# Decay arguments as two 15-row products in two row tiles, with the mask replaced by a relu pass

**Trace summary.** The page is one execution under the profiler, slowest core; times in us unless marked ns, Lnnn a source line. Parts: engine busy times, 40 slices in busy tenths (PEclk is TensorE's granted clock), DMA queues, the critical chain, the costliest instruction groups (busy, mean ns, idle before and its releaser), DMA issues. The chain is left out here.

```text
span 1392.9 us, 20564 instructions
## 1 busy us (share of the span) xinstructions
PE 1219.8 (88%) x6550; PEld 743.3 (53%) x6550; DVE 883.6 (63%) x1608; ACT 476.3 (34%) x1033; POOL 484.3 (35%) x414
## 2 busy tenths in 40 slices
PE   5889998989989899999898527999999999999950
PEld 2366665666666666666574325444444444444420
DVE  3779768697587874976776484444444444444437
ACT  1245534444445443444443113222222222222210
POOL 6031331333413233134143222444444444444420
PEclk9999999999999989999999756999999999999985
DMA  9542322332224312322210197968898998955548
GB/s 333 167 155 63 108 59 65 103 108 74 74 71 115 108 38 87 86 88 61 86 46 25 38 361 280 342 141 248 249 359 225 312 290 235 291 95 93 95 102 330
DMA packets 96741, 216.14 MB, mean 155 GB/s; under 512 B 18420, under 2 KB 43252, under 8 KB 91636
## 3 DMA queue, kind: packets, MB, share of 16 engines
q1 hardware_dynamic: 71192, 159.61, 34.0%
q0 software_dynamic: 18848, 46.02, 15.5%
q10 hardware_dynamic: 6592, 9.13, 1.9%
HBM read 168.26 MB, written 46.47 MB: 154 GB/s over the span
## 5 line engine op out<-in xcount | busy, mean ns | idle before, releaser
L1646 PE MATMUL bank<-wr,xT 128*128 x672 | 303.1, 594 | 0.2 <-issue 0.2
L525 PE MATMUL bank<-hT,wring 128*128 128x256 f32 x1152 | 269.6, 384 | 1.7 <-ACT hT L674 1.7
L525 PEld LDWEIGHTS bank<-hT,wring 128*128 128x128 f32 x1152 | 214.4, 192 | 42.6 <-issue 17.6
L1604 POOL DMA_INDIRECT acc_d<-yo,idx x82 | 130.1, 1587 | 242.2 <-DVE yo L1735 237.9
L1646 PEld LDWEIGHTS bank<-wr,xT 128*128 128x128 f32 x672 | 128.1, 191 | 160.2 <-issue 160.2
L1713 DVE TENSOR_TENSOR gu<-bank,br 128x512 f32<-128x512 f32 x84 | 58.1, 692 | 220.4 <-PE bank L1646 220.4
L1157 DVE TENSOR_TENSOR M<-M,cbm 128x1024 f32<-128x1024 f32 x128 | 190.0, 1487 | 10.5 <-ACT M L750 10.3
L750 ACT ACTIVATE M<-bank 128x512 f32<-128x512 f32 x256 | 138.6, 596 | 143.8 <-PE bank L487 143.5
L1662 PE MATMUL bank<-wr,at 128*128 x328 | 154.5, 593 | 0.0
L1695 ACT ACTIVATE at<-bank 128x256 f32<-128x256 f32 x83 | 31.8, 383 | 338.6 <-PE bank L1653 338.6
L591 PE MATMUL bank<-wout,yg 128*128 128x512 f32 x256 | 128.4, 648 | 0.0
(11 more groups left out here) (236 smaller groups left out, 1598.6 us busy)
## 6 DMA issues: line engine op xcount, KB each, us to landing
wr<-in_wexp SPq DMA_DIRECT2D x32, 1536.0 KB, 9.4
wring<-in_w_in SPq DMA_DIRECT2D x40, 512.0 KB, 4.4
wring<-zw_d SPq DMA_DIRECT2D x32, 512.0 KB, 3.8
br<-in_bexp SPq DMA_DIRECT2D x32, 512.0 KB, 10.1
acc_d<-zero SPq DMA_DIRECT2D x2, 4352.0 KB, 19.0
x_in<-in_x SPq DMA_DIRECT2D x8, 512.0 KB, 5.2
x<-in_x SPq DMA_DIRECT2D x16, 256.0 KB, 4.0
x_d<-x SPq DMA_DIRECT2D x16, 256.0 KB, 3.9
```

Source lines behind the costliest of these rows:

```text
L525: last = nc.tensor.matmul(t[:, side * UT:(side + 1) * UT], w[:, k, side * P:(side + 1) * P], hT[:, k, :], start=(k == 0), stop=(k == KH - 1))
L1604: pool.indirect_dma_start(acc_d[s % 2], rows(s), yo[s % 4][:, :], None, compute_op=ALU.add).then_inc(scattered[s % 2], 16)
L1646: product = nc.tensor.matmul(GUB[c][:, :], xT[c][:, k * P:(k + 1) * P], part(wr, rings[u + LAG], k * 2 * FF, 2 * FF), start=(k == 0), stop ...
```

**Timings so far.**

- time, median of 3 runs: 1391.98 us (1391.55 to 1409.54)
- the profiled execution: 1394.62 us, span 1392.9 us
- TensorE products / weight loads: 1219.8 us (88%) / 743.3 us (53%)
- VectorE: 883.6 us (63%)
- ScalarE: 476.3 us (34%)
- GpSimd: 484.3 us (35%)

**Computes.**

```python
dt = softplus(dt + dt_bias)
dA = exp(dt * -exp(A_log))                     # per head, 64 heads of 16
state = state * dA_t + (dt_t * x_t) * B_t      # per token
y_t = einsum('bghps,bgs->bghp', state, C_t)
y = y + D * x
g = y * silu(z)
g = g * rsqrt(mean(g ** 2, -1) + EPS) * norm_w
out = g @ W_out
```

**Change tried.** The 64 mask rows go. Each of the two argument products of a step now has 15 rows: one at partitions 0 to 14, one at 32 to 46. The heads are dealt to the two row tiles, so the cumulative sums are stored in another order, by twice as many row loads and by copies in two halves. Where s > t the argument is now a positive number, so ScalarE runs relu(-x) from the bank into M, and then exp(-x) in place; the product with the masked C-B matrix clears those places, as it did before. The sum of squares is taken with the ones as the stationary 32 columns in four column tiles, copied to SBUF, and closed by one narrow product. The modulation rows run two and four side by side in column tiles. Some steps of the schedule move by one, among them the residual sum, the second norm and the router's product; the shared banks are chosen by when VectorE or ScalarE has read them.

```diff
-ROWS = DEC + P // 2
-FAR = -32768.0
-ALL_STEPS = range(-STEPS, CHUNKS * NG + NG + 3)
+ALL_STEPS = range(-STEPS, CHUNKS * NG + NG + 4)
...
-        mv = sb("mv", [ROWS, 2, 32 * P], BF16)
-        st = sb("st", [ROWS, 2, 8 * P], BF16)
+        mv = sb("mv", [32 + DEC, 2, 16 * P], BF16)
+        st = sb("st", [32 + DEC, 2, 4 * P], BF16)
...
-                            pe.wait_ge(s_exp, j - 1)
-                        g = (a % 4) * 2 + i
-                        nc.tensor.matmul(bank[j % 2][:, :], st[:, f, g * P:(g + 1) * P], mv[:, f, g * 512:(g + 1) * 512],
+                            pe.wait_ge(s_neg, j - 1)
+                        g, rows = a % 4, slice(32 * i, 32 * i + DEC)
+                        nc.tensor.matmul(bank[j % 2][:, :], st[rows, f, g * P:(g + 1) * P], mv[rows, f, g * 512:(g + 1) * 512],
                                          start=True, stop=True).then_inc(s_arg, 1)
...
                         for k in range(8):
-                            last = nc.tensor.matmul(t[:, 0:1], sq[:, k, :], ones[:, 0:1], start=(k == 0), stop=(k == 7))
+                            last = nc.tensor.matmul(t[32 * (k % 4):32 * (k % 4 + 1), 0:P], ones[:, 0:32], sq[:, k, :],
+                                                    start=(k < 4), stop=(k >= 4))
+                    elif kind == "sum":
+                        was_read(pe, ("ss", u))
+                        last = nc.tensor.matmul(t[:, 0:1], sqs[:, :], ones[:, 0:1], start=True, stop=True)
...
-                def mod_row(j):
-                    pe.wait_ge(s_wm[j], 16)
-                    if j >= 2:
-                        pe.wait_ge(s_row2, j - 1)
+                def mod_rows(js):
+                    for j in js:
+                        pe.wait_ge(s_wm[j], 16)
                     for k in range(KH):
-                        last = nc.tensor.matmul(bank[j % 2][0:BATCH, :], sct[:, k, :], wm[j][:, k, :], start=(k == 0),
-                                                stop=(k == KH - 1))
-                    last.then_inc(s_mod, 1)
+                        for j in js:
+                            rows, i = mod_at[j]
+                            last = nc.tensor.matmul(bank[i][rows, :], sct[:, k, :], wm[j][:, k, :], start=(k == 0),
+                                                    stop=(k == KH - 1))
+                            if k == KH - 1:
+                                last.then_inc(s_mod, 1)
...
-                    if -12 <= n <= -9:
-                        mod_row(n + 14)
+                    if n == -9:
+                        mod_rows(range(2, 6))
...
-                            nc.scalar.activation(M[m % 3][:, i * 512:(i + 1) * 512], bank[i][:, :], ACT.Exp).then_inc(s_exp, 1)
+                            nc.scalar.activation(M[m % 3][:, i * 512:(i + 1) * 512], bank[i][:, :], ACT.Relu,
+                                                 scale=-1.0).then_inc(s_neg, 1)
+                        for i in range(2):
+                            act.wait_ge(s_neg, 2 * m + i + 1)
+                            now = M[m % 3][:, i * 512:(i + 1) * 512]
+                            nc.scalar.activation(now, now, ACT.Exp, scale=-1.0).then_inc(s_exp, 1)
...
-                        reads(name, nc.vector.tensor_scalar(ss[:, :], t[:, 0:1], 0.25 / DI, EPS, ALU.mult, ALU.add))
+                        reads(name, nc.vector.tensor_copy(sqs[:, :], t[:, 0:P]))
+                    elif kind == "sum":
+                        reads(name, nc.vector.tensor_scalar(ss[:, :], t[:, 0:1], 0.25 / DI / 32, EPS, ALU.mult, ALU.add))
```

More of the change, by code:

```diff
@@ L53 @@
 TRIO = 3
-ALL_STEPS = range(-STEPS, CHUNKS * NG + NG + 3)
+ALL_STEPS = range(-STEPS, CHUNKS * NG + NG + 4)
 CHANNEL_STEPS = {3: [0], 4: [1, 2], 5: [3, 4], 6: [5, 6], 7: [7], 8: [8], 10: [9]}
 GATE_STEPS = {11: [0], 12: [1, 2], 13: [3, 4], 14: [5, 6], 15: [7]}
+LEFT_NEXT = ("cb", "inter", "ss", "sum", "u", "lg", "dt", "cum", "cumT")
 TURN_STEPS = {9: [0], 10: [1], 11: [2], 12: [3], 15: [4]}
-CONST = 25
+CONST = 20
 def ahead_at(n):
@@ L90, in chunk_at @@
         names += [("wo", c - 1, 0), ("ss", c - 1)]
-    if a == 2 and c > 1:
+    if a == 0 and c > 1:
+        names += [("h2T", c - 2)]
+    if a == 3 and c > 1:
         names += [("lg", c - 2)]
     if a == 2 and 0 < c <= CHUNKS:
-        names += [("wo", c - 1, 1)]
+        names += [("wo", c - 1, 1), ("sum", c - 1)]
     if a == 3 and 0 <= c < CHUNKS and q < NQ - 1:
@@ L98, in chunk_at @@
         names += [("cb", c + 1)]
-    if a == 7 and c > 0:
-        names += [("h2T", c - 1)]
     if a == 7 and 0 <= c < CHUNKS - 1 and (c + 1) % NQ > 0:
@@ L125, in plan_banks @@
 def plan_banks():
-    uses, closed, place, is_open = [0] * 8, [0] * 8, {}, set()
+    uses, closed, place, is_open = [0] * 8, [(-99, 0)] * 8, {}, set()
     at = 0
@@ L139, in plan_banks @@
                 is_open.discard(place[tile][0])
-                closed[place[tile][0]] = at
+                closed[place[tile][0]] = (n + (1 if name[0] in LEFT_NEXT else 2), at)
     return place
@@ L224, in mixer @@
         sq = sb("sq", [P, 8, P])
+        sqs = sb("sqs", [P, P])
         lg = sb("lg", [P, EXP])
@@ L236, in mixer @@
         before = cbm[0]
-        rest = soft[0:HEADS, 1:3, :].rearrange("p a b -> p (a b)")
+        rest = sq[0:HEADS, 0:2, :].rearrange("p a b -> p (a b)")
         h2T = soft
-        modr = wout[0:BATCH, 0:6, :].rearrange("p a b -> p (a b)")
+        mod_at = {j: (slice(32 * (j % 2 if j < 2 else j - 2), 32 * (j % 2 if j < 2 else j - 2) + BATCH), int(j > 1))
+                  for j in range(6)}
         wm = [yg[:, :, :, :].rearrange("p i (k a) t -> p (i k) (a t)", a=4)]
@@ L249, in mixer @@
         mupd = cums[:, 0:HEADS]
-        one_of_4 = M[0][0:ROWS, 0:2 * P].bitcast(BF16).rearrange("p (j t) -> p j t", t=P)
-        two_of_t = M[0][0:ROWS, 2 * P:4 * P].bitcast(BF16).rearrange("p (j t) -> p j t", t=P)
+        one_of_4 = M[0][0:DEC, 0:2 * P].bitcast(BF16).rearrange("p (j t) -> p j t", t=P)
         s_c = sem("s_c")
@@ L305, in mixer @@
         s_arg = sem("s_arg")
+        s_neg = sem("s_neg")
         s_exp = sem("s_exp")
@@ L385, in decay_rows @@
                         sp.wait_ge(s_arg, 2 * (NG * (c - 1) + 4 * f + 4))
[L386 to L392, removed]
+                    now = cum_d[c // 2][:, :, tokens(c)].rearrange("(f r h) i t -> f r i h t", f=2, r=2)[f]
+                    for r in range(2):
+                        sp.dma_start(mv[32 * r:32 * r + 3, f, :].rearrange("i (h t) -> i h t", t=P),
+                                     now[r]).then_inc(rows_in[f], 16)
+                        for i in range(3):
+                            sp.dma_start(st[32 * r + 3 + 4 * i:32 * r + 7 + 4 * i, f, :].rearrange("j (g t) -> j g t", t=P),
+                                         now[r, i].rearrange("(g j) t -> j g t", j=4)).then_inc(rows_in[f], 16)
                 def residual(c):
@@ L420, in _ @@
                             sp.dma_start(zw_d[2 * (n + 14) + k], zw[n + 14][:, :, k * UT:(k + 1) * UT]).then_inc(s_zw_d, 16)
-                    if n == -7:
+                    if n == -6:
                         sp.wait_ge(s_row, 1)
-                        sp.dma_start(mod_d[:, :], modr).then_inc(s_rows, 16)
-                    if n == -6:
-                        sp.wait_ge(s_rows, 16)
+                        for j in range(2, 6):
+                            rows, i = mod_at[j]
+                            sp.dma_start(mod_d[:, j * HID:(j + 1) * HID], wout[rows, i, :]).then_inc(s_rows, 16)
+                    if n == -5:
+                        sp.wait_ge(s_rows, 64)
                         sp.dma_start(wout[:, :, :], w_out).then_inc(s_wo, 16)
@@ L440, in _ @@
                         if u < 0:
-                            sp.wait_ge(s_const, CONST + 1)
-                            sp.wait_ge(s_mvc, 1)
+                            sp.wait_ge(s_const, CONST)
+                            sp.wait_ge(s_mvc, 2)
                         decay_rows(2 * (u + 1), 0)
@@ L449, in _ @@
                         decay_rows(2 * u + 1, 1)
-                    if a == 4 and 0 < c <= CHUNKS:
+                    if a == 5 and 0 < c <= CHUNKS:
                         sp.wait_ge(s_x2b, c)
                         sp.dma_start(x2_d[(c - 1) * P:c * P, :], x2[:, :]).then_inc(s_sx, 16)
-                    if a == 6 and 0 < c <= CHUNKS:
+                    if a == 7 and 0 < c <= CHUNKS:
                         sp.wait_ge(s_h2, c)
@@ L478, in arg @@
                     if a % 4 == 0:
-                        pe.wait_ge(rows_in[f], 64 * (c + 1))
+                        pe.wait_ge(rows_in[f], 128 * (c + 1))
                     for i in range(2):
@@ L602, in work @@
                     close_bank(name, last)
-                def mod_row(j):
-                    pe.wait_ge(s_wm[j], 16)
-                    if j >= 2:
-                        pe.wait_ge(s_row2, j - 1)
+                def mod_rows(js):
+                    for j in js:
+                        pe.wait_ge(s_wm[j], 16)
```

(85 more changed lines are left out.)

**Effect.** Change in run time: -1.3%.

The changed kernel takes 1378.62 us (median of 4 runs, 1375.92 to 1379.3) against 1391.95 for the kernel before in the same session. The ratio is 0.9866, with a 95% interval from 0.9822 to 0.991: 1.3% faster (1.0% by the medians; one of the four runs of the kernel before took 1409.54 us). The profiled span went from 1392.9 to 1377.6 us.

The account below looks back on a forecast made before the run. TensorE was taken to bound the mixer stage, busy 94 of 100 us. Savings of 39.6, 14.6 and 6 us, some 60, less 18 us lost to waits, left 42 us: 1350 us predicted, range 1322 to 1383.

Parts of the forecast that it names:

- a sum of 60 us of TensorE's time: TensorE savings: argument products 39.6 us, sums of squares 14.6 us, later modulation rows 6 us, together some 60 us.
- 18 us for waits: Mixer stage: of the 60 us saved, 18 us lost because some steps wait for VectorE, leaving 42 us.
- the pair: Mixer steps: two 15-row argument products in different row tiles and banks run side by side, saving about 39.6 us.
- The sums of squares: Each of 16 chunks: TensorE's passes fall from 1.8 to 0.9 us, 14.6 us less in all.
- The start: Four later modulation rows fall from 14.4 us to about a quarter; counted as 6 us, since loads and VectorE work share it.
- standing at 86%: Mixer stage: with the stage 8% shorter, VectorE stands near 86% busy, in fixed order, so some steps wait for it.
- The rival, 1409 us: Mixer: VectorE waits out the additional ScalarE pass in half of 128 steps; 77 us come back against 60 saved, near 1409 us.

**Why the prediction was wrong.**

The main cause of the measured gain is the pair of argument products side by side: with the pair put back into one row tile, and all else of the change kept, the kernel took 1400.26 us and stood at 1.0025 of the kernel before (0.9993 to 1.0057), against 0.9866 (0.9822 to 0.991) with the change whole. That part alone is worth about 1.6%, 22 us. The forecast was 42 us, from a sum of 60 us of TensorE's time less 18 us for waits; measured were 13 us by the medians, 12 to 25 us by the interval of the ratio. The step that failed is that sum of 60 us: its largest term, the pair, was put at 39.6 us and was 25.6 us, and of the two others one arrived by half and one not at all. Term by term:

**The pair was priced wrong.** The step said that with two row tiles "one of each pair goes", at the mean busy time of 309 ns a product, 39.6 us. The trace showed 25.6 us (79.2 to 53.6 us busy). One pair in the timeline of TensorE before, then after (start, length, operation, count):

```profile
752.36 0.60 PE L487 MATMUL bank<-mv,st 79*128 79x512 bf16 x2
```

```profile
743.74 0.39 PE L490 MATMUL bank<-mv,st 15*128 15x512 bf16 x2
```

Back to back, the two products were already overlapped: together 0.60 us, where one alone shows 0.38. What the second adds to the queue is 0.21 us, and that is all that can go. 128 pairs at 0.21 make 27 us. The rows of the kernel before already allowed this: 2 x 309 ns for two less 384 ns, the mean of one, is 234 ns, 30 us for 128 pairs. The Trainium skill has a rule for a packed group (TensorE: Matmul & The Clock Gate, section "Measured speedup vs the span model"): it takes the time of one product and some 4 ns for each further tile. The trace agrees: the pair takes 0.39 us.

**The sums of squares were sized rightly and about half of them did not arrive.** TensorE's time for them fell from 29.4 to 14.8 us, as forecast. With the old form put back the changed kernel lost 6 us, not 14.6. The new form has two products with a VectorE copy between them, and VectorE waits 63 us for them, where it waited 38 us in the kernel before and 32 us with the old form put back. That these waits take the rest is argued, not shown.

**The start gave nothing.** The step counted 6 us for modulation rows side by side. With the later four put back one at a time the kernel took 1378.73 us, with all six (the first two in part) 1375.57, against 1378.62: no difference clear of the noise. Their saving on TensorE is real (TensorE reaches the transposes of the cumulative sums at 58.4 us in place of 62.7), but it is not on the path: with all six put back it reaches them at 63.4 us, and the first arguments come at 87.5 us, no later than the changed kernel's 88.1. Against the kernel before, the changed one comes to the second chunk late: VectorE's ninth product of M with the masked C-B matrix, which begins that chunk, starts at 128.9 us in place of 120.6, 8.3 us later. After the transposes, which come 4.3 us earlier, VectorE reads those sums 14.3 us later in place of 8.5, since two modulation rows (4.1 us) and other small work now stand between; the first arguments follow that by 15.5 us in place of 14.1, the first mask product by 2.6 in place of 1.5, and the first chunk takes 38.2 us in place of 33.8, 8.5 us of it at half clock (1.2 GHz) where there was none. That sums to the 8.3 us. The rows of TensorE in the start of the changed kernel, and the products of the kernel before that answer to the second to fourth line:

```profile
20.24 0.42 PE L629 MATMUL bank<-ident,wout 4*128 4x4 f32 x8 [1.49 <-DVE wout L932]
...
25.26 3.75 PE L528 MATMUL bank<-hT,wring 128*128 128x256 f32 x8 [1.74 <-ACT hT L684]
28.80 3.52 PE L537 MATMUL bank<-wdt,hT 128*128 128x64 f32 x16
32.11 9.97 PE L528 MATMUL bank<-hT,wring 128*128 128x256 f32 x40
...
73.55 3.78 PE L528 MATMUL bank<-hT,wring 128*128 128x256 f32 x8 [5.51 <-DVE sq L1150]
```

```profile
27.53 1.97 PE L525 MATMUL bank<-hT,wring 128*128 128x256 f32 x8 [1.74 <-ACT hT L674]
29.33 1.90 PE L534 MATMUL bank<-wdt,hT 128*128 128x64 f32 x16
31.06 3.67 PE L525 MATMUL bank<-hT,wring 128*128 128x256 f32 x16
```

TensorE ends the first two modulation rows 4.3 us earlier (18.8 us in place of 23.0), waits with gaps, comes to the projections 2.3 us earlier, and then runs them at half clock, granted from 24.1 to 34.4 us: 3.75 us in place of 1.97. What the narrow work saved there, the clock took, as the next projections start at 32.1 us in place of 31.1. Half clock before the first mask product rose from 6.8 to 32.4 us. The pieces of the 8.3 us were read from the two traces, not undone one by one, and one trace can be off by some 5 us here (with the pair in one row tile the ninth mask product came at 124.2 us). They need not be the modulation rows' at all: the kernel before with ScalarE's relu pass added, and nothing else, also came to its ninth mask product 5.6 us late (126.2 us), with 8.1 us at half clock in the first chunk.

**The price of ScalarE's pass was over-feared.** The 18 us deducted stood for VectorE waiting on the longer way and standing at 86%. The relu pass added to the kernel before costs 0.5%, 7 us by the ratio and 9.6 by the medians; left out of the changed kernel, it takes the later 15 chunks from 632.3 to 630.6 us, less than the scatter of 3 us between traces (two other kernels of the study with the pass and the same later chunks took 629.1 us). VectorE's share in the same stretch is 78 where 79 was before, not 86. The rival, 1409 us because VectorE waits out the pass in half of the steps, did not come: VectorE waits for M 25 us more in all (35.3 in place of 10.3), and TensorE's wait for VectorE's product grew by only 3 us (25.0 to 28.0).

In ratios, the parts give 1.6% for the pair, 0.4% for the sums, nothing for the rows, less 0.5% for the pass (as the kernel before pays it): 1.5%, against 1.3% measured. The difference is well within the intervals; the doubled row loads, the copies in halves and the moved steps were not isolated and lie in it.

**What to carry to other kernels.**

The price of one of several back-to-back products is what it adds to the queue, not its own duration: read a pair in the timeline, and take the single length away from it. TensorE being 94% busy did mean that most of the argument products' saving came through (about 22 of 26 us), but of the sums of squares, which now need a further hop over VectorE, less than half did (6 of 14.6 us), and work off the path gave nothing. Where a start has gaps, TensorE work that is done sooner can be followed by a lower granted clock instead of an earlier end: here the projections began 2.3 us earlier, ran at 1.2 GHz, and the next ones began 1 us later than before.

**What the runs showed of the hardware.**

VectorE's mask product became faster though nothing in it changed: 190.0 to 165.7 us for 128. Its shortest and median stayed. The durations (min, median, max in ns) before, then after:

```profile
L1157 DVE TENSOR_TENSOR M<-M,cbm x128: 1190/1219/3079, 86.8 to 774.2; 128x1024 f32<-128x1024 f32 x128
```

```profile
L1179 DVE TENSOR_TENSOR M<-M,cbm x128: 1190/1218/2617, 90.7 to 760.0; 128x1024 f32<-128x1024 f32 x128
```

Sorted by whether a GpSimd instruction ran for over 0.2 us of its time: without one, 1215 ns on average and never over 1227, in both kernels (63 and 86 of them); with one, 1749 ns before (65 of them) and 1458 after (42). Not every meeting goes with a longer product (the shortest of these took 1190 and 1209 ns); the longest took 1.9 us more. So the schedule decides how often VectorE meets GpSimd: 65 times before, 42 after. The Trainium skill says that GpSimd shares its SBUF interfaces with VectorE and that instructions with two SBUF inputs contend there (GPSIMD Engine Reference, section "Specifications"); the mask product has two, and these traces agree. With the old sums of squares put back into the changed kernel, the mean rose again to 1443 ns. How much of the changed kernel's time this saved was not measured by itself; with the argument products put back into one row tile the 128 mask products took 166.5 us, as quick as in the changed kernel, and the kernel was still no faster than the one before.
